# The first attention of a small vision tower: DVE, ScalarE, GpSimd and SyncE step orders, and the broadcast of the row maxima in two halves

### What is the reference?

```python
q = (x @ Wq + bq).reshape(b_, s_, H, D)                     # x: layer norm of the tokens
v = (x @ Wv + bv).reshape(b_, s_, H, D)
qa = jnp.concatenate([q, jnp.ones((b_, s_, H, 1), q.dtype)], axis=-1)
bits = (jnp.einsum('bshe,ey->bshy', qa, hyperplanes) >= 0).astype(jnp.int32)
buckets = jnp.einsum('bshy,y->bsh', bits, 2 ** jnp.arange(NH, dtype=jnp.int32))
scores = jnp.einsum('bhid,bhjd->bhij', qh, qh) / math.sqrt(E)
same = (bkt[:, :, :, None] == bkt[:, :, None, :]).astype(scores.dtype)
att = jax.nn.softmax(scores * (C - 2.0 + same), axis=-1)    # C = 32
out = jnp.einsum('bhij,bhjd->bhid', att, vh)
h = h + transposed(out)
```

### Which lines change?

It reorders the calls of a step on SP, ACT, DVE and POOL; PE keeps its order. On SP the store of the deviations moves to the head of the step and belongs to a pair one step nearer, its broadcast load follows the store of the denominators, the load of the denominators goes behind the store of image 0's maxima, and the load of the reciprocals right behind their store. Each broadcast of maxima is cut into two halves of two heads, three DMAs each, with a semaphore each. On ACT `same(1, 1)` goes ahead of the second exponential, and the outputs and the copy of v ahead of the first. On DVE the guess of the reciprocal root moves ahead of `divide` and works one pair nearer, and the reciprocals go behind `products` of image 1. On POOL all four subtractions go ahead of the Newton steps. Of the cleared buffers only the padding is cleared, and `nmb` is not.

```diff
@@ -490,12 +490,19 @@
 
             @block.vector
             def _(dve):
-                cleared = (*xh, *qp, *bits, *vm, *vr, *nm, *nmb)
-                for b in cleared:
+                for b in vr:
                     nc.vector.memset(b[:], 0.0).then_inc(sem("cleared"), 1)
+                for b in xh:
+                    nc.vector.memset(b[:, :, T:TP], 0.0)
+                for b in (*qp, *bits):
+                    nc.vector.memset(b[:].rearrange("p g i t -> p (g i) t")[:, :, T:TP], 0.0)
+                for b in nm:
+                    nc.vector.memset(b[:, :, 4:32], 0.0)
+                for b in vm:
+                    nc.vector.memset(b[:].rearrange("p i h d -> p (i h) d")[:, :, D + 1:32], 0.0)
                 nc.vector.memset(half3[:], 1.5)
                 nc.vector.memset(eps[:], EPS_LN)
-                dve.wait_ge(sem("cleared"), len(cleared))
+                dve.wait_ge(sem("cleared"), len(vr))
                 dve.wait_ge(sem("const"), 16 * 7)
                 nc.vector.tensor_scalar(below[:], col[:, 2:3], -1.0, None, ALU.mult)
                 for b in vm:
@@ -514,24 +521,34 @@
                     hold(sp, sem("pass"))
                     sp.wait_ge(sem("m_st"), 16 * (2 * p + (im + 1)))
                     src = max_dram[im]
-                    sp.dma_start(nmb[im][:, 0:2, :, :].rearrange("p g j t -> p (g j t)"),
-                                 src[:, 0:4, :].rearrange("g j t -> g (j t)").rearrange(
-                                     "(o g) c -> o g c", o=1).broadcast_to([128, 2, 4 * T])).then_inc(
-                                         sem(f"nmb{im}"), 16)
-                    for g in range(2):
-                        sp.dma_start(nmb[im][64 * g:64 * g + 64, 2, :, :].rearrange("p j t -> p (j t)"),
-                                     src[g, 0:4, :].rearrange("(o j) t -> o (j t)", o=1).broadcast_to(
-                                         [64, 4 * T])).then_inc(sem(f"nmb{im}"), 16)
+                    for h in range(2):
+                        js = slice(2 * h, 2 * h + 2)
+                        sp.dma_start(nmb[im][:, 0:2, js, :].rearrange("p g j t -> p g (j t)"),
+                                     src[:, js, :].rearrange("g j t -> g (j t)").rearrange(
+                                         "(o g) c -> o g c", o=1).broadcast_to([128, 2, 2 * T])).then_inc(
+                                             sem(f"nmb{im}{h}"), 16)
+                        for g in range(2):
+                            sp.dma_start(nmb[im][64 * g:64 * g + 64, 2, js, :].rearrange("p j t -> p (j t)"),
+                                         src[g, js, :].rearrange("(o j) t -> o (j t)", o=1).broadcast_to(
+                                             [64, 2 * T])).then_inc(sem(f"nmb{im}{h}"), 16)
 
                 def store_max(s, im):
                     p = s.i + 1
                     sp.wait_ge(sem("nmT"), 2 * p + (im + 1))
                     hold(sp, sem("pass"))
-                    after(sp, sem(f"nmb{im}"), 48 * p)
+                    for h in range(2):
+                        after(sp, sem(f"nmb{im}{h}"), 48 * p)
+                        hold(sp, sem("pass"))
                     sp.dma_start(max_dram[im].rearrange("g j t -> (g j) t"), nmT[im][:]).then_inc(sem("m_st"), 16)
 
                 def step(s):
                     i = s.i
+                    if s.has(3):
+                        p = s.mod(3, 2)
+                        sp.wait_ge(sem("rs"), (i + 4) * NEWTON_OPS)
+                        hold(sp, sem("pass"))
+                        after(sp, sem(f"rsb{p}"), 16 * s.half(3))
+                        sp.dma_start(std_dram[p, 0:N2].rearrange("(r c) -> r c", c=VC), rstd[:]).then_inc(sem("std_st"), 16)
                     if s.has(0):
                         keys_max(s, 0, 1)
                     if s.has(-1):
@@ -541,18 +558,23 @@
                         after(sp, sem("den"), 16 * (i - 2))
                         sp.dma_start(den_dram[p].rearrange("(j c) -> j c", j=4),
                                      osb[p][D:128:32].rearrange("j g t -> j (g t)")).then_inc(sem("den_st"), 16)
+                    if s.has(3):
+                        p = s.mod(3, 2)
+                        sp.wait_ge(sem("std_st"), 16 * (i + 4))
+                        hold(sp, sem("pass"))
+                        after(sp, sem("xh"), i + 2)
+                        sp.dma_start(rsb[p][:], std_dram[p, 0:N2].rearrange("(o c) -> o c", o=1).broadcast_to(
+                            [128, N2])).then_inc(sem(f"rsb{p}"), 16)
+                    if s.has(1):
+                        store_max(s, 0)
+                    if s.has(-1):
+                        p = s.mod(-1, 2)
                         sp.wait_ge(sem("den_st"), 16 * i)
                         hold(sp, sem("pass"))
                         after(sp, sem("rec"), i - 1)
                         sp.dma_start(den[:], den_dram[p].rearrange("(r c) -> r c", c=26)).then_inc(sem("den"), 16)
                     if s.has(1):
-                        store_max(s, 0)
-                    if s.has(4):
-                        p = s.mod(4, 2)
-                        sp.wait_ge(sem("rs"), (i + 5) * NEWTON_OPS)
-                        hold(sp, sem("pass"))
-                        after(sp, sem(f"rsb{p}"), 16 * s.half(4))
-                        sp.dma_start(std_dram[p, 0:N2].rearrange("(r c) -> r c", c=VC), rstd[:]).then_inc(sem("std_st"), 16)
+                        keys_max(s, 1, 0)
                     if s.has(5):
                         sp.wait_ge(sem("vrow"), i + 6)
                         hold(sp, sem("pass"))
@@ -564,17 +586,6 @@
                         hold(sp, sem("pass"))
                         after(sp, sem("att"), i - 2)
                         sp.dma_start(rec_dram[p].rearrange("(r c) -> r c", c=26), rec[:]).then_inc(sem("rec_st"), 16)
-                    if s.has(1):
-                        keys_max(s, 1, 0)
-                    if s.has(4):
-                        p = s.mod(4, 2)
-                        sp.wait_ge(sem("std_st"), 16 * (i + 5))
-                        hold(sp, sem("pass"))
-                        after(sp, sem("xh"), i + 3)
-                        sp.dma_start(rsb[p][:], std_dram[p, 0:N2].rearrange("(o c) -> o c", o=1).broadcast_to(
-                            [128, N2])).then_inc(sem(f"rsb{p}"), 16)
-                    if s.has(-1):
-                        p = s.mod(-1, 2)
                         sp.wait_ge(sem("rec_st"), 16 * i)
                         hold(sp, sem("pass"))
                         after(sp, sem("att"), i - 2)
@@ -783,16 +794,16 @@
                 def step(s):
                     if s.has(5):
                         square(s)
+                    if s.has(-1):
+                        outputs(s, -1, 1)
+                    if s.has(1):
+                        v_copy(s)
                     if s.has(0):
                         exponentials(s, 0, 0, 0)
-                    if s.has(-1):
-                        outputs(s, -1, 1)
-                    if s.has(1):
-                        v_copy(s)
+                    if s.has(1):
+                        same(s, 1, 1)
                     if s.has(0):
                         exponentials(s, 0, 0, 1)
-                    if s.has(1):
-                        same(s, 1, 1)
                     if s.has(5):
                         v_row(s)
                     if s.has(0):
@@ -858,7 +869,7 @@
                                             ALU.mult).then_inc(sem("xh"), 1)
 
                 def guess(s):
-                    nth = s.i + 5
+                    nth = s.i + 4
                     dve.wait_ge(sem("vc"), 16 * (nth + 1))
                     after(dve, sem("rs"), nth * NEWTON_OPS)
                     after(dve, sem("std_st"), 16 * nth)
@@ -891,19 +902,20 @@
                         max_rows(s, 0)
                     if s.has(3):
                         normal(s)
+                    if s.has(4):
+                        guess(s)
                     if s.has(-2):
                         divide(s)
+                    if s.has(1):
+                        products(s, 1)
                     if s.has(-1):
                         reciprocals(s)
                     if s.has(1):
-                        products(s, 1)
                         row_max(s, 1)
                     if s.has(6):
                         center(s)
                     if s.has(1):
                         max_rows(s, 1)
-                    if s.has(5):
-                        guess(s)
                 steps(dve, LEAD, LAG, LOOP0, step)
 
 
@@ -911,7 +923,7 @@
             def _(pool):
                 def less_max(s, im, x):
                     i, p = s.i, scr[s.mod(0, 2)][im]
-                    pool.wait_ge(sem(f"nmb{im}"), 48 * (i + 1))
+                    pool.wait_ge(sem(f"nmb{im}{x}"), 48 * (i + 1))
                     for j in (2 * x, 2 * x + 1):
                         v = p[:, j, :].rearrange("p (x t) -> p x t", t=T)
```

(14 more changed lines are left out.)

### What did one profiled run look like?

How to read it: one execution, slowest core, us unless ns; L and a number is a source line. 1 busy time by engine, 2 the same in 40 slices (tenths; PEclk the granted TensorE clock), 3 DMA queues, 4 the chain that set the end, 5 groups by cost and what they waited for, 6 DMA issues and landing times. The chain is left out here.

```text
span 3147.9 us, 91697 instructions
## 1 busy us (share of the span) xinstructions
PE 2659.8 (84%) x33498; PEld 1755.8 (56%) x33499; DVE 2007.9 (64%) x3894; ACT 1614.4 (51%) x2625; POOL 1712.8 (54%) x2925
## 2 busy tenths in 40 slices
PE   3996788887888888775999999999999992888887
PEld 2443454444454445442566666666666661777776
DVE  8895777777677767762456666666666663455554
ACT  3553666666666666651555555555555540444443
POOL 3883777676777777762244444444444455333333
PEclk8997999999999999995999999999999995999999
DMA  6321454445554544450111111111211111555554
GB/s 258 113 91 30 142 150 145 150 145 149 145 149 146 159 136 149 145 156 24 28 50 56 57 56 57 56 57 56 91 56 58 56 55 59 175 178 180 176 181 140
DMA packets 218013, 351.29 MB, mean 112 GB/s; under 512 B 65456, under 2 KB 122928, under 8 KB 216496
## 3 DMA queue, kind: packets, MB, share of 16 engines
q1 hardware_dynamic: 200256, 296.83, 31.5%
q0 software_dynamic: 15232, 37.98, 3.3%
q10 hardware_dynamic: 2160, 11.45, 0.9%
HBM read 299.40 MB, written 46.57 MB: 110 GB/s over the span
## 5 line engine op out<-in xcount | busy, mean ns | idle before, releaser
L917 POOL TENSOR_TENSOR lsh_scr<-lsh_scr,lsh_nmb 128x507 f32<-128x507 f32 x512 | 583.8, 1174 | 271.4 <-DMA lsh_nmb<-maxima 267.6
L1439 DVE TENSOR_REDUCE att_nmx<-att_s 128x6 f32<-128x1014 f32 x256 | 310.7, 1214 | 270.4 <-PE att_s L1176 270.2
L736 ACT ACTIVATE lsh_scr<-lsh_scr 128x1014 f32<-128x1014 f32 x256 | 267.9, 1047 | 361.3 <-POOL lsh_scr L917 360.1
L1345 ACT ACTIVATE att_prob<-att_s 128x1014 f32<-128x1014 f32 x256 | 260.2, 1017 | 191.7 <-PE att_s L1176 190.5
L1614 POOL DMA_INDIRECT t_sorted<-att_rows,att_dest x192 | 189.2, 986 | 289.0 <-DVE att_dest L1542 243.3
L1771 POOL DMA_INDIRECT out<-moe_ys,moe_ids x176 | 170.2, 967 | 295.7 <-DVE moe_ys L1871 290.9
L818 DVE SCALAR_TENSOR_TENSOR lsh_scr<-lsh_fac,lsh_s 128x2028 f32<-128x2028 bf16 x128 | 288.2, 2252 | 66.7 <-PE lsh_s L603 66.4
L826 DVE TENSOR_REDUCE lsh_nm<-lsh_scr 128x12 f32<-128x2028 f32 x128 | 290.3, 2268 | 4.4
L752 ACT ACTIVATE lsh_fac<-lsh_s,lsh_col 128x2028 bf16<-128x2028 f32 x128 | 249.8, 1951 | 57.4 <-PE lsh_s L603 55.8
L1808 PE MATMUL moe_y<-hT,moe_hid 128*128 x1408 | 202.5, 287 | 36.4 <-issue 32.4
L229 PE MATMUL tok_pst<-tok_xg,tok_w 128*128 128x384 f32 (+1 forms) x520 | 192.0, 525 | 42.1 <-DMA tok_w<-in_wtok 29.5
(11 more groups left out here) (259 smaller groups left out, 6452.9 us busy)
## 6 DMA issues: line engine op xcount, KB each, us to landing
lsh_nmb<-maxima SPq DMA_DIRECT2D x128, 676.0 KB, 4.3
moe_w<-in_w SPq DMA_DIRECT2D x176, 256.0 KB
lsh_nmb<-maxima SPq DMA_DIRECT2D x256, 169.0 KB, 4.7
moe_xs<-t_sorted SPq DMA_DIRECT2D x176, 129.0 KB
att_rb<-reciprocals SPq DMA_DIRECT2D x64, 338.0 KB
tok_blk<-in_xblk SPq DMA_DIRECT2D x14, 896.0 KB, 4.6
hT<-in_ximg ACTq DMA_DIRECT2D x8, 1352.0 KB, 17.3
tok_pat<-in_xpatch SPq DMA_DIRECT2D x13, 832.0 KB, 6.2
```

The lines of the kernel that those rows point to most:

```text
L736: fn(p[:, 2 * x:2 * x + 2, :], p[:, 2 * x:2 * x + 2, :], ACT.Exp, scale=scale).then_inc(sem("exp"), 1)
L917: nc.gpsimd.tensor_tensor(v, v, nmb[im][:, :, j, :], ALU.add).then_inc(sem("sub"), 1)
L1345: fn(prob[im][:, j:j + 2, :], ps_s[:, j:j + 2, 0:3 * T], ACT.Exp, scale=scale).then_inc(sem("exp"), 1)
L1439: nc.vector.tensor_reduce(nmx[im][:, :, 32 * j + D:32 * j + D + 33:32].rearrange("p x j -> p j x"), ps_s[:, j:j + 2, 0:3 * T].rearrange("p ...
```

### How long did it take before?

| | |
|---|---|
| median of 3 runs | 3165.37 us (3163.5 to 3182.25) |
| the profiled execution | 3149.75 us, span 3147.9 us |
| granted TensorE clock, mean of the span | 0.95 |
| busy: PE, DVE, ACT, POOL (share of the span) | 84%, 64%, 51%, 54% |
| of 800 to 1200 us: PE, DVE, ACT, POOL busy | 328.8, 285.8, 252.2, 289.4 us of 400 |
| products (L818) in that stretch | 46, two a step: 23 steps |
| DMA engines' share in 800 to 1000 us | 0.52 |

### Did it help?

Run time went up by 4.6%.

The kernel after takes 3312.86 us (median; 3307.79 to 3316.79), the one before 3164.43 us beside it: a ratio of 1.0461, 95% interval 1.0434 to 1.0488. It is 4.6% slower.

The account below looks back on a forecast made before the run. The prediction took a loop through SP's single list of DMAs to bound the first attention. 3165 us before, plus 93 us for longer steps, minus 8 us for clearing, gave 3250 us, range 3140 to 3320 us.

Parts of the forecast that it names:

- main step: First attention: a loop through SP's single list of DMAs bounds the 17.4 us step; six issues for three add 3.3 us.
- the gain of DVE's path: DVE no longer waits for denominators and ACT matches image 1 earlier: alone about a microsecond a step saved.
- the size of a step's loss: First attention: a step of 18.9 us, 1.5 us more over 62 steps, 93 us.
- this load would land later: The deviations' load lands later, ahead of products of image 1; no size given.
- SP's list is 18 to 20 us long, 18.9 us taken: SP's loop a step: 18 us if short trips overlap better, 20 us behind loaded queues; 18.9 us taken.
- The sum: SP's loop added from its store trips, broadcasts and loads in a step of the first attention: 19.2 us.
- SP's issues as if each went fully into the step: Six issues where three were, twice a step: 3.3 us of SP's time more.
- The clearing: Clearing padding alone removes two 1.75 us memsets of nmb and most others: about 8 us less, once.
- The forecast way to a faster kernel: Shorter store trips, POOL starting earlier: SP's loop fits in 16.5 us, 3100 us; faster by over 1% had chance 0.17.

### Why was the prediction right in its direction and range, and which steps missed?

The prediction was 3250 us in a range of 3140 to 3320; 3312.86 us were measured, 4.6% slower. Its main step held: the first attention is bounded by a loop through SP's one list of DMAs, and the change makes that loop longer. Two steps missed: the gain of DVE's path, and the size of a step's loss.

**The main cause.** Every step of the first attention went from 17.33 to 19.80 us, as SP's list of DMAs, which repeats every step, became longer than the step was. Before, a step was 9.8 us of SP's own instructions, 6.3 us of waiting for its own transfers and 1.2 us of waiting for the other engines. The change makes six issues of a broadcast's three (3.6 us for 1.9 us until the next store), twice a step: SP's own instructions take 13.5 us. Halving alone, in an otherwise unchanged kernel, cost 4.3%, a step of 19.38 us in which SP waited for no engine at all. The new orders alone, with whole broadcasts, cost 2.9% (18.78 us), and there SP waited 5.1 us a step for other engines: that loss lies on a loop through DVE. The two don't add up, as the loops run side by side. In the kernel after both are nearly equal: SP waits 0.7 us a step for DVE, and its list without that wait was 19.35 us.

**The forecast that DVE's path would gain about a microsecond.** It did not. DVE lost its wait for the denominators (0.95 us a step before) and got one of 3.8 us for the deviations' broadcast, whose load now stands behind the six issues, and whose product stands ahead of products of image 1. The prediction said that this load would land later and gave it no time. It cost little, as SP's list lies right below: with the multiplication moved behind products of image 1 the step was 19.35 us, 0.45 us less.

**The forecast that SP's list is 18 to 20 us long, 18.9 us taken.** This held where it could be seen: when DVE's multiplication by the deviations was moved out of the way, or their load was issued early, the step stayed at 19.35 and 19.91 us, and SP came to the store of image 1's maxima 4.1 and 4.3 us after they were ready (0.5 us in the kernel after, 0.2 us before). In these two kernels SP waited for no engine. So SP's list is a floor of some 19.4 us, and in the kernel after the loop through DVE lies just above it, at 19.8 us. The trips that were waited out with nothing to issue are part of it: 2 us a step for the store of the reciprocals.

**The size: 1.5 us more a step forecast, 2.47 us measured.** The forecast added SP's list up to 19.2 us and then took 18.9 us, between 18 us with better overlap and 20 us behind loaded queues. The sum was nearly right. Measured from start to start (means over 20 steps of the kernel after, in us): image 1's maxima out and back 2.6 (forecast 3.3), their broadcast 3.6 (3.3), the denominators' store and the deviations' load 1.5 (1.2), image 0's maxima out and back 3.4 (3.3), their broadcast 3.55 (3.3), the row's load 1.1 (1.0), the reciprocals out and back 2.4 (2.5), their loads up to the next store 1.7 (1.3): together 19.85. The misses are two: the 0.3 us taken off the sum, and the 0.7 us a step in which SP waits for DVE, which the sum did not have; a shorter first trip pays for the longer broadcasts.

**PE's clock.** Products of image 1 come so late that PE stands idle some 4 us each step, and the granted clock falls to 0.50, that is 1.2 GHz, for the 6 us after. There PE does the bucket matches, the projection (its mean matmul 816 ns for 513), the transposes of the maxima and the next scores. The Trainium skill, in TensorE: Matmul & The Clock Gate, gives 1.2 GHz as the clock of an idle array (section Part 1: The HAM clock gate) and advises against gaps between bursts of matmuls (section Why this matters for your kernels); the trace agrees: PE was idle for 4.1 us and the clock of the next stretches was 0.50, and it was 1.00 in the stretches before the change that hold the same work. But it hardly cost time here. With halves alone, the low clock made the copy of image 1's maxima 1 us later, and SP, still busy with its issues, stored them 7.1 us after the start of products in steps at a high and at a low clock alike. In the kernel after, only the 0.7 us in which SP waits for DVE can come from the clock; how much of it does was not separated, and no run changed the clock alone.

**What an issue costs.** The forecast counted SP's issues as if each went fully into the step. Six tiny issues a step, 1.9 us of SP's time with no bytes behind them, cost 0.6% and 0.3 us a step: SP's waits for its own transfers fell by 0.8 us, and those for other engines from 1.2 to 0.4 us. Halving put 3.6 us more there. That used up all of the 1.2 us and got 0.4 us back from the trips, so some 2 us were left, which is what it cost. An issue was free as long as SP waited for others anyway, and no longer. Whether its packets, twice as many and half the size, also lengthen the trips was not separated; by the 0.4 us got back for the 0.8 us of the tiny issues that would be 0.4 us at most (estimate).

**What the new orders cost without the halves.** With whole broadcasts, half of the 2.9% was the place of the guess: its small operations stood between the deviations' product and products of image 1, just when POOL subtracts maxima. Two of them took 1.11 and 1.13 us instead of 0.15 and 0.16, and the product 1.12 us instead of 0.50. With the guess behind products the ratio went from 1.029 to 1.014. The Trainium skill, in SBUF — State Buffer, section SBUF: two separate sides, says that VectorE and GpSimd share a port pair under an exclusive lock that is held for a whole instruction, for GpSimd operations that read SBUF against VectorE ones with two SBUF inputs, and for GpSimd operations against VectorE ones in a two-port mode. The trace agrees: the product, with two SBUF inputs, was stretched, and the multiplication by a PSUM operand right beside it kept its 0.49 us. The two small operations ended at 811.84 and 813.01 us, where POOL's subtractions ended at 811.82 and 812.98 us, and one subtraction there took 1.41 us for 1.20. The scaling between the two (0.15 us) began 0.01 us ahead of POOL's next subtraction and was not stretched. The rest, 1.4%, stays open; in that kernel DVE still waits 3.0 us a step for the deviations' broadcast, and SP 3.0 us for the other engines.

**The clearing.** Forecast as 8 us less, once. The first row maxima start 4.6 us earlier, though the stage itself began 1.3 us later in that run: some 6 us. The memsets' time fell from 10.0 to 3.0 us. The constants' loads then end the setup in place of the memsets. This was read from the two traces, not run alone.

**The forecast way to a faster kernel**, 3100 us by shorter store trips, fell: the trip from the store of image 1's maxima to their broadcast did shrink, from 4.0 to 2.6 us, but everything behind the broadcast took more than that back. In both kernels the reciprocals' load stands right ahead of that store; the deviations' load and image 0's broadcast no longer do, which may be why the trip is shorter, but no run shows it. With whole broadcasts and the reciprocals' load put between that store and the broadcast, the deviations' load took 5.8 us to land instead of 3.7 us, and the kernel took 3386.74 us, the slowest of all.

### What carries over to other kernels?

When one engine issues all DMAs of a loop from one list in order, split its step into its own issues, its waits for its own transfers, and its waits for other engines. The last is all the slack there is: issues added beyond it (here 3.6 us for 1.2 us of slack) lengthen the step, however idle the other engines are. Cutting a transfer in halves brings its first part nearer, but here it doubled the issues. Removing a wait from such a list by moving a large load forward moves the wait to whatever then queues behind it. Before a slower engine, or a lower clock, is called the cause of a longer step, look whether the list that closes the loop waits for it: in steps at a low and at a high clock the store came at the same time.

### What did the runs show of the hardware?

- Two small DVE operations took 1.1 us instead of 0.15 us when they fell among POOL's subtractions on SBUF, each until a subtraction ended. DVE's busy time over 400 us was 311.7 us with whole broadcasts, in 21 steps, against 285.8 us in 23 steps before, though it did the same operations.
- The time of an issue on SP did not go with its bytes: 0.38 us for 676 KB to 128 partitions, 0.54 us (median, before) for 169 KB and 0.58 us (median, after) for 84.5 KB to 64 partitions, 0.25 us for 32 bytes (0.34 us from one to the next), and 0.87 us for the 1.3 KB column of the variances. The same 338 KB to 128 partitions took 0.39 us as the first half of a broadcast and 0.59 us as the second.
- After 4 us of idle time the granted clock was 0.50 for 6 us, and it fell in nearly every step, so that the mean over the stage went from 0.95 to 0.87. The way from products of image 1 to the copy of their maxima took 5.1 us at the full clock, in the kernel before as in the one with halves alone, and up to 6.4 us at the low one.
